# Self-attention's row maxima in pairs of heads on the two halves of the array, from the three leading products, with equal column pieces

## The chip, the core and the metric

The kernel runs on one core of one Trainium2 chip. The metric is the device time of one execution in microseconds (us), the median of the runs taken. Engines are named as in the profile: PE is TensorE's matmul stream, PEld its weight loads, DVE is VectorE, ACT is ScalarE, POOL is GpSimd, SP is SyncE, whose queue issues nearly all DMAs here.

## What is computed

The program is a whole block of several layers; the change is in one of them, a self-attention with a global token in front (here cut to what matters):

```python
def _L1_attn_ref(x, global_token, qkv_w, proj_w, proj_b):
    B, S, C = x.shape                 # 4, 1024, 256; 16 heads of 16
    scale = D ** (-0.5)
    xg = jnp.concatenate([g, x], axis=1)
    N = S + 1
    qkv = (xg @ qkv_w.T).reshape(B, N, 3, H, D)
    blk = jnp.arange(N) // 64
    mask = blk[:, None] >= blk[None, :]
    attn = jnp.einsum('bhqd,bhkd->bhqk', q, k) * scale
    attn = jnp.where(mask[None, None], attn, -jnp.inf)
    attn = jax.nn.softmax(attn, axis=-1)
    out = jnp.einsum('bhqk,bhkd->bhqd', attn, v)
    return out[:, 1:, :].reshape(...) @ proj_w.T + proj_b
```

The softmax needs one number for each query and head, the row's maximum over the keys that the mask lets through. It is subtracted from the scores before the exponential; any number near it would do as well, since it cancels between the sum and the values.

## The kernel before

**Tiles.** Queries and keys come as three bfloat16 parts each (high, middle, low), written to memory by the stage before, `self_attention_inputs`. `AttentionTiles` holds, for four heads at a time (R = 4), the tiles `qs` and `ks` with 113 rows: six products of parts with 16 rows each (`Q_ROWS`, `K_ROWS`: high by high, high by middle, middle by high, middle by middle, high by low, low by high), 16 rows for the mask, and one row for the shift, where `ks` is 1 and `qs` holds minus the maximum. One matmul over all 113 rows gives masked and shifted scores (L2156); one over the first 112 gives masked scores without the shift (L2138). `masks` (L1750 to L1754) fills the mask rows of the four buffers s once, `loads` (L1756 to L1763) the product rows for each turn. Both are issued on SP, the masks at the start of `self_attention_inputs` behind its first two input loads (L1809), the first loads in its last pair of steps, ahead of that step's stores (L1829 to L1831).

**Turns.** With 4 batches of 16 heads there are 16 turns of four heads; a loop over batches holds four turns (s = 0 to 3), and the last four stand behind it. Turn n computes scores, exponentials and values for its heads, and PE also issues in it the maxima of turn n+1.

**Maxima.** `m_units` cuts the maxima into units: for each of 8 tiles of 128 queries w = min(128 t + 192, 1024) keys, two heads in one unit where w is at most 512, else one head with two matmuls (512 and the rest); a last unit takes the global key for the four heads (L2133). That is 27 units over two PSUM buffers `ps_m` of two banks. DVE reduces each to minus its maximum (L2106, L2108, L2110), joins the global key (L2113), PE transposes the 32 columns (`turn_neg`, L2145), DVE casts them (L2116), and one DMA on SP writes them to the shift row (`neg_back_in`, L2035). The next turn of PE waits for that DMA.

**Order on PE.** It is written out: `pieces` lists the scores of four heads for a key tile (two, then two) and the values of the key tile before (L2170: float32, four heads in four 32-column tiles of the array), and the table `m_until` sets how many units of maxima are issued after each piece, in proportion to its columns (`SPREAD` = 0.9: all units are out at nine tenths of the turn; `NEG_AFTER` = 1: the transpose follows one piece behind the last unit). ACT takes the exponential of each score tile (L2089) out of three PSUM buffers `ps_x`.

Of the kernel before, what the change touches and what calls it, by code (L numbers as in the profile page):

```python
# [1946 lines left out]
def self_attention(nc, tiles, oT, sums, ident):  # L1947
# [3 lines left out]

    with ExitStack() as ctx:
        pl = Pools(nc, ctx, "sa")
        R, KM, loads = tiles.R, tiles.KM, tiles.loads
# [6 lines left out]
        negx = pl.sb("negx", [P, R])  # L1961
# [548 lines left out]
```

## Time and profile before

| what | value |
| --- | --- |
| time, median of 3 runs | 2360.14 us (2358.6 to 2369.43) |
| the profiled execution | 2368.04 us, of which its span is 2366.3 us |
| PE busy | 1982.5 us (84% of the span) |
| PE weight loads busy | 1192.0 us (50%) |
| DVE busy | 1331.7 us (56%) |
| ACT busy | 884.0 us (37%) |
| POOL busy | 546.0 us (23%) |
| granted TensorE clock, mean | 0.871 of full speed |
| DMA | 200.42 MB, mean 85 GB/s |

The shares of busy time are means over stages that have different limits. Self-attention's main part is the longest stage; the maxima's matmuls are one group of 832 in the costliest groups, 223.3 us at L2138, beside 238.5 us of scores at L2156 and 206.7 us of values at L2170. A busy PE is a PE with matmuls under way; what a matmul costs is read from the starts of neighbours.

### The profile page before, as it was taken

What the parts mean: (1) busy time and instruction counts of PE and PEld (TensorE: products, weight loads), DVE (VectorE), ACT (ScalarE), POOL (GpSimd) and SP (SyncE); (2) the same over time, 40 slices, a digit from 0 to 9 for tenths busy, and PEclk for the clock granted to TensorE, in tenths of its full rate; (3) what the DMA queues carried; (4) which work ended last, traced back from release to release, by engine and by line L of the source; (5) the groups of instructions that cost most, each with busy time, mean ns of one, the idle gap of its engine ahead of it and who ended that gap; (6) DMA issues with size and microseconds to landing.
All of it is one profiled execution on the core that took longest, in us unless ns stands there. A gap on an engine that the chain in (4) does not pass through costs nothing. (4 is left out here: it accounts for less than half of the span.)

```text
span 2366.3 us, 35670 instructions
## 1 busy us (share of the span) xinstructions
PE 1982.5 (84%) x11472; PEld 1192.0 (50%) x11472; DVE 1331.7 (56%) x2184; ACT 884.0 (37%) x1846; POOL 546.0 (23%) x487
## 2 busy tenths in 40 slices
PE   7968999949999999949689889899995758776597
PEld 4543434438887888845423333333332434444486
DVE  2335667645653444754476666667651546887344
ACT  1101333326443444212236666566662004333243
POOL 0001544420073002743110000000001216666000
PEclk8766989969999999979869988999997669888799
DMA  2223123233264333535874453544302330110221
GB/s 78 80 66 116 40 69 94 70 108 112 71 210 141 103 106 103 162 112 156 226 95 60 52 70 50 65 55 55 42 11 71 121 94 23 41 40 18 75 71 54
DMA packets 193924, 200.42 MB, mean 85 GB/s; under 512 B 41909, under 2 KB 168713, under 8 KB 193509
## 3 DMA queue, kind: packets, MB, share of 16 engines
q1 hardware_dynamic: 183652, 172.09, 30.5%
q0 software_dynamic: 6656, 16.80, 2.3%
q10 hardware_dynamic: 3456, 9.44, 1.3%
q8 instruction: 97, 1.59, 0.3%
q14 instruction: 63, 0.51, 0.1%
HBM read 121.45 MB, written 76.69 MB: 84 GB/s over the span
## 5 line engine op out<-in xcount | busy, mean ns | idle before, releaser
L2089 ACT ACTIVATE sa_pT<-sa_ps_x 128x512 f32<-128x512 f32 (+4 forms) x832 | 346.3, 472 | 221.5 <-PE sa_ps_x L2156 212.9
L2110 DVE TENSOR_REDUCE sa_neg<-sa_ps_m 128x1 f32<-128x576 f32 (+4 forms) x320 | 314.6, 1008 | 67.2 <-PE sa_ps_m L2138 63.1
L2156 PE MATMUL sa_ps_x<-sl_qs,sl_ks 113*128 113x512 bf16 (+4 forms) x832 | 238.5, 345 | 27.2 <-ACT sa_pT L2089 9.1
L2138 PE MATMUL sa_ps_m<-sl_ks,sl_qs 112*128 112x512 bf16 (+3 forms) x832 | 223.3, 356 | 28.1 <-DMA sa_ident<-in_ident 20.1
L2170 PE MATMUL sa_ps_o<-sa_pT,sa_v 128*32 128x256 f32 (+9 forms) x3072 | 206.7, 342 | 4.7 <-ACT sa_pT L2089 1.6
L2138 PEld LDWEIGHTS sa_ps_m<-sl_ks,sl_qs 112*128 112x128 bf16 x832 | 69.0, 104 | 170.8 <-issue 72.0
L2108 DVE TENSOR_REDUCE sa_neg<-sa_ps_m 128x2 f32<-128x384 f32 (+2 forms) x96 | 77.2, 824 | 121.3 <-PE sa_ps_m L2138 121.2
L2156 PEld LDWEIGHTS sa_ps_x<-sl_qs,sl_ks 113*128 113x128 bf16 x832 | 73.7, 102 | 134.2 <-ACT sa_pT L2089 69.6
L2069 POOL COPY sa_v<-sl_vin 128x576 f32<-128x576 f32 x16 | 10.7, 669 | 484.4 <-DMA sl_vin<-values 484.0
L1447 PE MATMUL ff_ps_h<-ff_xS_high,ff_w_high 128*128 128x512 f32 x256 | 103.6, 405 | 9.3 <-DVE ff_xS_low L1199 9.2
L2170 PEld LDWEIGHTS sa_ps_o<-sa_pT,sa_v 128*32 128x32 f32 (+1 forms) x3072 | 62.2, 109 | 82.5 <-issue 75.1
L1062 POOL DMA_INDIRECT sorted_in<-ff_xr,ff_slot x64 | 67.3, 1052 | 154.9 <-DVE ff_slot L1271 133.6
L1447 PE MATMUL ff_ps_h<-ff_xS_low,ff_w_high 128*128 128x512 f32 x256 | 102.1, 399 | 0.0
L1447 PE MATMUL ff_ps_h<-ff_xS_high,ff_w_low 128*128 128x512 f32 x256 | 101.7, 397 | 0.0
L758 PE MATMUL xa_ps_s<-xa_kblk,xa_qT 128*128 (+1 forms) x128 | 80.7, 716 | 15.7 <-ACT xa_qT L597 9.7
L565 POOL TENSOR_TENSOR xa_e<-xa_e,xa_top 128x1024 f32<-128x1024 f32 x32 | 60.9, 1903 | 142.8 <-DVE xa_top L714 142.8
L1070 POOL DMA_INDIRECT ff_late<-sorted_out,ff_slot x44 | 46.1, 1047 | 204.2 <-DMA sorted_out<-ff_late 192.1
L1364 DVE TENSOR_TENSOR ff_silu<-ff_silu,ff_ps_h 128x256 f32<-128x256 f32 x71 | 29.9, 422 | 103.7 <-ACT ff_silu L1168 103.7
L758 PE MATMUL xb_ps_s<-xb_kblk,xb_qT 128*128 (+1 forms) x128 | 67.7, 657 | 24.3 <-ACT xb_qT L599 20.9
L626 ACT ACTIVATE xa_e<-xa_e 128x1024 f32<-128x1024 f32 x32 | 33.8, 1056 | 139.2 <-POOL xa_e L565 139.2
L626 ACT ACTIVATE xb_e<-xb_e 128x1024 f32<-128x1024 f32 x32 | 33.8, 1057 | 135.3 <-POOL xb_e L565 135.3
L565 POOL TENSOR_TENSOR xb_e<-xb_e,xb_top 128x1024 f32<-128x1024 f32 x32 | 61.2, 1911 | 92.5 <-DVE xb_top L714 92.5
(320 smaller groups left out, 4380.0 us busy)
## 6 DMA issues: line engine op xcount, KB each, us to landing
sl_ks<-keys SPq DMA_DIRECT2D x96, 128.1 KB
sl_qs<-queries SPq DMA_DIRECT2D x96, 128.0 KB
sorted_in<-xa_zero SPq DMA_DIRECT2D x8, 1152.0 KB, 5.6
ff_late<-sorted_in SPq DMA_DIRECT2D x71, 128.0 KB, 2.2
sorted_out<-ff_late SPq DMA_DIRECT2D x71, 128.0 KB, 1.7
ff_xr<-rows SPq DMA_DIRECT2D x16, 512.0 KB, 4.8
ff_late<-in_ff_up ACTq DMA_DIRECT2D x12, 512.0 KB, 4.1
queries<-si_parts SPq DMA_DIRECT2D x24, 256.0 KB
```

The costliest lines, as they stand in the source:

```text
L565: pool.tensor_tensor(e[:, s], e[:, s], top[:, s].to_broadcast([P, NH, S2]), ALU.subtract).then_inc(shifted, 1)
L626: act.activation(e[:, s], e[:, s], ACT.Exp).then_inc(exped, 1)
L758: last = pe.matmul(ps_s[s % 2][:, c], qT[:, p, c, tile], keys, start=True, stop=not first)
L1062: pool.indirect_dma_start(xs, bass.IndirectOffsetOnAxis(slot[:, j, n:n + 1], 0), xr[:, g % 2, t], None).then_inc(scattered[g % 2], 16)
L1070: pool.indirect_dma_start(back[c % 3][:, t, j], None, ys, bass.IndirectOffsetOnAxis(slot[:, j, n:n + 1], 0)).then_inc(gathered[c % 3], 16)
L1447: last = pe.matmul(ps_h[n % 2][:, m], w12[a][:, i, k, m * HID + c * P:m * HID + (c + 1) * P], xS[b][:, k], start=k == 0 and s == 0, stop=k ...
L2089: act.activation(pT[:, k % 2, g, 0:hi - lo], ps_x[:, (x_after[k] + g) % NB_X, 0:hi - lo], ACT.Exp, scale=0.25).then_inc(exped, 1)
L2108: dve.tensor_reduce(neg[:, gs[0]:gs[1] + 1, t], buf[:, :, 0:w], axis=AX.X, op=ALU.max, negate=True).then_inc(m_done, 1)
L2110: dve.tensor_reduce(neg[:, gs[0], t:t + 1], buf[:].rearrange("p a n -> p (a n)")[:, 0:w], axis=AX.X, op=ALU.max, negate=True).then_inc(m_d ...
L2138: last = pe.matmul(ps_m[i % 2][:, a + j, 0:hi - lo], qs[0:KM, s, g, t * P:(t + 1) * P], ks[0:KM, s, g, lo:hi], start=True, stop=True)
L2156: last = pe.matmul(to[:, 0:hi - lo], ks[:, s, g, c * P:(c + 1) * P], qs[:, s, g, lo:hi], start=True, stop=True)
L2170: last = pe.matmul(ps_o[32 * g:32 * g + 32, 512 - w + a:512 - w + z], v4[0:rows, s, c, g], pT[0:rows, k % 2, g, a:z], start=k == first_of[ ...
```

## The change

The maxima come from the three leading products alone (48 rows) and the 16 mask rows, 64 rows in all. For heads 0 and 1 of a turn these stand in rows 0 to 63 of the tiles, for heads 2 and 3 in rows 64 to 127, and the other three products (and for heads 2 and 3 further rows of zeros) in the other half. A unit is now a pair of heads (q and q + 2), one on each half of the array, issued one behind the other into the two banks of a PSUM buffer. Columns are cut into equal pieces: whole up to 512, else two halves (2 x 288, 2 x 352, 2 x 416, 2 x 480, 2 x 512). There are 26 such units and one for the global key. The scores use rows 0 to 112 for heads 0 and 1 and rows 0 to 127 for heads 2 and 3. DVE keeps three minima for each query, head and tile (`neg3`, set to 3e38 at the start) and joins them in one reduce of 96 numbers. The shift rows are written by two DMAs. Each product is loaded by two DMAs of two heads in place of one of four; the masks take 28 DMAs in place of 8.

```diff
     R = 4
     Q_ROWS, K_ROWS = (0, 0, 1, 1, 0, 2), (0, 1, 0, 1, 2, 0)
-    KR = len(Q_ROWS) * HD
     NBLK = 16
-    KM = KR + NBLK
-    N_MASKS = 16 * 2
-    N_LOADS = 16 * (2 * len(Q_ROWS) + 2)
+    HALF = P // 2
+    LEAD = 3
+    N_MASKS = 16 * 7
+    N_LOADS = 16 * (4 * len(Q_ROWS) + 2)
...
-        self.qs = ctx.enter_context(nc.sbuf_tensor("sl_qs", [self.KM + 1, R, R, S], BF16))
-        self.ks = ctx.enter_context(nc.sbuf_tensor("sl_ks", [self.KM + 1, R, R, N1 + 3], BF16))
+        self.qs = ctx.enter_context(nc.sbuf_tensor("sl_qs", [P, R, R, S], BF16))
+        self.ks = ctx.enter_context(nc.sbuf_tensor("sl_ks", [P, R, R, N1 + 3], BF16))
...
+    def of_lead(self, g):
+        return slice(0, self.HALF) if g < 2 else slice(self.HALF, P)
+    def of_all(self, g):
+        return slice(0, self.shift_row(0) + 1) if g < 2 else slice(0, P)
+    def shift_row(self, r):
+        return (self.HALF if r == 0 else 0) + self.LEAD * HD
...
     def masks(self, sp):
+        n, at = self.NBLK, self.LEAD * HD
         for s in range(self.R):
-            sp.dma_start(self.qs[self.KR:self.KM, s], self.mask_q[:, None, :].to_broadcast([self.NBLK, self.R, S])).then_inc(self.loaded[s], 16)
-            sp.dma_start(self.ks[self.KR:self.KM + 1, s, :, 0:N1],
-                         self.mask_k[:, None, :].to_broadcast([self.NBLK + 1, self.R, N1])).then_inc(self.loaded[s], 16)
+            for r in range(2):
+                heads, lead, rest = slice(2 * r, 2 * r + 2), r * self.HALF + at, (1 - r) * self.HALF + at
+                used = 1 if r == 0 else n
+                sp.dma_start(self.qs[lead:lead + n, s, heads], self.mask_q[0:n, None, :].to_broadcast([n, 2, S])).then_inc(self.loaded[s], 16)
+                sp.dma_start(self.ks[lead:lead + n, s, heads, 0:N1], self.mask_k[0:n, None, :].to_broadcast([n, 2, N1])).then_inc(self.loaded[s], 16)
+                sp.dma_start(self.ks[rest:rest + used, s, heads, 0:N1],
+                             self.mask_k[n:n + used, None, :].to_broadcast([used, 2, N1])).then_inc(self.loaded[s], 16)
+            sp.dma_start(self.qs[at:at + n, s, 2:4], self.mask_q[n:2 * n, None, :].to_broadcast([n, 2, S])).then_inc(self.loaded[s], 16)
     def loads(self, sp, b, s, start=False):
         for j, (zq, zk) in enumerate(zip(self.Q_ROWS, self.K_ROWS)):
-            sp.dma_start(self.qs[HD * j:HD * (j + 1), s], self.q_v[zq, s, b]).then_inc(self.loaded[s], 16)
-            sp.dma_start(self.ks[HD * j:HD * (j + 1), s, :, 0:N1], self.k_v[zk, b, s]).then_inc(self.loaded[s], 16)
+            for r in range(2):
+                heads = slice(2 * r, 2 * r + 2)
+                row = self.HALF * (r if j < self.LEAD else 1 - r) + HD * (j % self.LEAD)
+                sp.dma_start(self.qs[row:row + HD, s, heads], self.q_v[zq, s, b][:, heads]).then_inc(self.loaded[s], 16)
...
         neg = pl.sb("neg", [P, R, CH])
-        negx = pl.sb("negx", [P, R])
+        neg3 = pl.sb("neg3", [P, 3, 2, 2, CH])
         negT = pl.sb("negT", [R * CH, 2, P], BF16)
...
         m_units = []
         for t in range(CH):
             w = min(P * t + 192, S)
-            m_units += [((g, g + 1), t, w) for g in range(0, R, 2)] if w <= 512 else [((g,), t, w) for g in range(R)]
-        m_units.append((tuple(range(R)), CH, 1))
+            cuts = (0, w) if w <= 512 else (0, w // 2, w)
+            m_units += [(q, t, z, cuts[z], cuts[z + 1]) for z in range(len(cuts) - 1) for q in range(2)]
+        m_units.append((None, CH - 1, 2, S, N1))
...
-        m_work = [len(gs) * w + 120 for gs, t, w in m_units]
+        m_work = [hi - lo + 120 for q, t, z, lo, hi in m_units]
...
         def neg_back_in(sp, n_copied, s, k):
             sp.wait_ge(m_done, 1 + n_copied * NR)
-            sp.dma_start(qs[KM:KM + 1, s].rearrange("o g (i t) -> o (g i) t", t=P), negT[:, s % 2]).then_inc(neg_back[s % 2], 16)
+            for r in range(2):
+                row = tiles.shift_row(r)
+                sp.dma_start(qs[row:row + 1, s, 2 * r:2 * r + 2].rearrange("o g (i t) -> o (g i) t", t=P),
+                             negT[2 * CH * r:2 * CH * (r + 1), s % 2]).then_inc(neg_back[s % 2], 16)
...
-                    if t == CH:
-                        dve.tensor_reduce(negx[:], buf[:, 0, 0:R, None], axis=AX.X, op=ALU.max, negate=True).then_inc(m_done, 1)
-                    elif len(gs) == 2:
-                        dve.tensor_reduce(neg[:, gs[0]:gs[1] + 1, t], buf[:, :, 0:w], axis=AX.X, op=ALU.max, negate=True).then_inc(m_done, 1)
+                    if q is None:
+                        dve.tensor_reduce(neg3[:, z, :, :, t], buf[:, :, 0:2, None], axis=AX.X, op=ALU.max, negate=True).then_inc(m_done, 1)
                     else:
-                        dve.tensor_reduce(neg[:, gs[0], t:t + 1], buf[:].rearrange("p a n -> p (a n)")[:, 0:w], axis=AX.X, op=ALU.max,
-                                          negate=True).then_inc(m_done, 1)
+                        dve.tensor_reduce(neg3[:, z, :, q, t], buf[:, :, 0:hi - lo], axis=AX.X, op=ALU.max, negate=True).then_inc(m_done, 1)
                 dve.wait_ge(m_done, 1 + n * NR + NM)
-                dve.tensor_tensor(neg[:, :, CH - 1], neg[:, :, CH - 1], negx[:], ALU.min).then_inc(neg_done, 1)
+                dve.tensor_reduce(neg[:].rearrange("p g t -> p (g t)"), neg3[:].rearrange("p z r q t -> p (r q t) z"), axis=AX.X,
+                                  op=ALU.min).then_inc(neg_done, 1)
                 dve.wait_ge(m_ready, 1 + n * NR + NR)
-                dve.wait_ge(neg_back[s % 2], 1 + reused * 16)
+                dve.wait_ge(neg_back[s % 2], 1 + reused * 32)
                 dve.tensor_copy(negT[:, s % 2], ps_m[NM % 2][0:R * CH, 0, 0:P]).then_inc(m_done, 1)
+            dve.memset(neg3[:], 3e38).then_inc(neg_set, 1)
+            dve.wait_ge(neg_set, 2)
...
-                gs, t, w = m_units[i]
+                q, t, z, lo, hi = m_units[i]
                 pe.wait_ge(m_done, 1 + n * NR + i - 1 if i or type(n) is not int or n else 1)
-                for a, g in enumerate(gs):
-                    if t == CH:
-                        last = pe.matmul(ps_m[i % 2][:, 0, a:a + 1], qs[0:KM, s, g, S - P:S], ks[0:KM, s, g, S:N1],
-                                         start=True, stop=True)
-                        continue
-                    for j, lo in enumerate(range(0, w, 512)):
-                        hi = min(lo + 512, w)
-                        last = pe.matmul(ps_m[i % 2][:, a + j, 0:hi - lo], qs[0:KM, s, g, t * P:(t + 1) * P], ks[0:KM, s, g, lo:hi],
-                                         start=True, stop=True)
+                for g in range(R) if q is None else (q, q + 2):
+                    rows, a = tiles.of_lead(g), g % 2 if q is None else 0
+                    last = pe.matmul(ps_m[i % 2][:, g // 2, a:a + hi - lo], qs[rows, s, g, t * P:(t + 1) * P], ks[rows, s, g, lo:hi],
+                                     start=True, stop=True)
...
-                        last = pe.matmul(to[0:1, g:g + 1], ks[:, s, g, S:N1], qs[:, s, g, S - 1:S], start=True, stop=True)
+                        rows = tiles.of_all(g)
+                        last = pe.matmul(to[0:1, g:g + 1], ks[rows, s, g, S:N1], qs[rows, s, g, S - 1:S], start=True, stop=True)
                 else:
-                    last = pe.matmul(to[:, 0:hi - lo], ks[:, s, g, c * P:(c + 1) * P], qs[:, s, g, lo:hi], start=True, stop=True)
+                    rows = tiles.of_all(g)
+                    last = pe.matmul(to[:, 0:hi - lo], ks[rows, s, g, c * P:(c + 1) * P], qs[rows, s, g, lo:hi], start=True, stop=True)
...
                 ahead = not (tail and s == R - 1)
-                pe.wait_ge(neg_back[s % 2], 1 + (b * 2 + s // 2) * 16 + 16)
+                pe.wait_ge(neg_back[s % 2], 1 + (b * 2 + s // 2) * 32 + 32)
```

On PE, the opening of a turn before (ps_x are the scores, ps_m the maxima; the shape is the output's):

```order
L2156 MATMUL sa_ps_x<-sl_qs,sl_ks 128x512 x2
L2130 ISA
L2138 MATMUL sa_ps_m<-sl_ks,sl_qs 128x192 x2
L2156 MATMUL sa_ps_x<-sl_qs,sl_ks 128x512
L2130 REGISTER_ALU
L2138 MATMUL sa_ps_m<-sl_ks,sl_qs 128x192 x2
L2151 REGISTER_ALU
L2156 MATMUL sa_ps_x<-sl_qs,sl_ks 128x512
L2151 REGISTER_ALU
L2156 MATMUL sa_ps_x<-sl_qs,sl_ks 128x512
L2130 REGISTER_ALU
L2138 MATMUL sa_ps_m<-sl_ks,sl_qs 128x320 x2
```

The same opening of a turn with the change:

```order
L2178 MATMUL sa_ps_x<-sl_qs,sl_ks 128x512 x2
L2155 ISA
L2158 MATMUL sa_ps_m<-sl_ks,sl_qs 128x192 x2
L2178 MATMUL sa_ps_x<-sl_qs,sl_ks 128x512
L2171 REGISTER_ALU
L2178 MATMUL sa_ps_x<-sl_qs,sl_ks 128x512
L2155 REGISTER_ALU
L2158 MATMUL sa_ps_m<-sl_ks,sl_qs 128x192 x2
L2171 REGISTER_ALU
L2178 MATMUL sa_ps_x<-sl_qs,sl_ks 128x512
L2171 REGISTER_ALU
L2178 MATMUL sa_ps_x<-sl_qs,sl_ks 128x512
```

The maxima's pieces stand at nearly the same places between the scores, each now a pair on 64 rows where it was two matmuls on 112 rows.

On SP, the input loads and masks in the stage before, as they were (sl_qs and sl_ks are the tiles of queries and keys, the shape is the destination's); the last two rows stand four times:

```order
L1806 DMA si_wv<-in_sa_wv 128x512
L1806 DMA si_gt<-in_sa_global 128x2
L1809 DMA si_xr<-rows 128x4x256 x2
L1752 DMA sl_qs<-in_mask_q 16x4x1024
L1753 DMA sl_ks<-in_mask_k 17x4x1025
```

And now; the last seven rows, for one of the four buffers, stand four times:

```order
L1825 DMA si_wv<-in_sa_wv 128x512
L1825 DMA si_gt<-in_sa_global 128x2
L1828 DMA si_xr<-rows 128x4x256 x2
L1766 DMA sl_qs<-in_mask_q 16x2x1024
L1767 DMA sl_ks<-in_mask_k 16x2x1025
L1768 DMA sl_ks<-in_mask_k 1x2x1025
L1766 DMA sl_qs<-in_mask_q 16x2x1024
L1767 DMA sl_ks<-in_mask_k 16x2x1025
L1768 DMA sl_ks<-in_mask_k 16x2x1025
L1770 DMA sl_qs<-in_mask_q 16x2x1024
```

Four times two DMAs became four times seven, none on 17 rows; the input load of the third step (L1809 before, L1828 now) stands behind all of them on this queue.

## Rows read from the trace of the kernel before

**Rows 1.** Stretches: span, us, busy by engine (count), PEclk, DMA share, GB/s.
```profile
1065.00:1082.00 17.00, 16.31 (x50) 9.62 (x49) 3.96 (x6) 4.56 (x8) 12.30 (x19) 0.77 0.25 42
1088.40:1092.00 3.60, 0.01 (x1) 0.01 (x1) 0.69 (x1) 0.56 (x1) 0.96 (x2) 1.00 0.75 259
1092.00:1098.10 6.10, 6.10 (x25) 5.14 (x26) 0.69 (x1) 1.09 (x2) 0.00 (x0) 0.72 0.51 150
1158.00:1166.00 8.00, 6.52 (x24) 4.08 (x22) 4.36 (x8) 1.47 (x3) 2.44 (x4) 1.00 1.10 126
1184.60:1213.80 29.20, 21.58 (x57) 3.94 (x57) 24.58 (x29) 0.00 (x0) 3.83 (x4) 0.50 0.52 65
1213.80:1766.40 552.60, 503.41 (x4575) 193.21 (x4575) 374.10 (x435) 344.18 (x827) 9.37 (x14) 0.93 0.44 55
```

**Rows 2.** PE's waits, 1213.8 to 1766.4: total us, times, longest us.
```profile
PE sa_ps_m L2145 <- DVE sa_neg L2113: 11.1, 15, 0.8
PE sa_ps_x L2156 <- issue: 8.1, 3, 4.1
```

**Rows 3.** Timeline of PE in a turn: start us, us, instruction, shapes.
```profile
1300.62 0.38 PE L2156 MATMUL sa_ps_x<-sl_qs,sl_ks 113*128 113x512 bf16 x1
1300.93 0.64 PE L2170 MATMUL sa_ps_o<-sa_pT,sa_v 128*32 128x256 f32 x8
1301.50 0.39 PE L2138 MATMUL sa_ps_m<-sl_ks,sl_qs 112*128 112x512 bf16 x1
```

**Rows 4.** Timeline of PE in the first layer, full clock.
```profile
56.42 0.81 PE L345 MATMUL la_ps_y<-la_wo,la_oT 65*128 65x256 f32 x3
57.16 0.37 PE L376 MATMUL la_ps_a<-la_qT,la_kT 64*128 64x128 f32 x1
```

**Rows 5.** Timeline of PE in a turn, at half clock.
```profile
1327.53 0.74 PE L2138 MATMUL sa_ps_m<-sl_ks,sl_qs 112*128 112x320 bf16 x2
1328.20 0.93 PE L2170 MATMUL sa_ps_o<-sa_pT,sa_v 128*32 128x512 f32 x4
```

**Rows 6.** Stretches of one turn, columns as in rows 1.
```profile
1434.70:1441.50 6.80, 6.64 (x46) 3.23 (x50) 2.01 (x4) 5.32 (x13) 0.00 (x0) 0.50 0.25 42
1441.50:1472.20 30.70, 28.59 (x289) 10.74 (x285) 22.96 (x26) 18.14 (x48) 0.67 (x1) 1.00 0.51 62
```

**Rows 7.** Stretches of the stage xa, columns as in rows 1.
```profile
202.40:226.30 23.90, 23.34 (x24) 5.99 (x24) 7.57 (x8) 2.11 (x2) 5.71 (x3) 0.50 0.07 22
226.30:229.70 3.40, 3.40 (x11) 2.10 (x10) 2.60 (x3) 1.20 (x2) 0.07 (x1) 0.50 0.00 0
229.70:233.00 3.30, 3.30 (x8) 0.88 (x6) 2.08 (x3) 1.06 (x1) 2.90 (x2) 0.99 0.01 2
```

**Rows 8.** Timeline of PE in the stage xa.
```profile
204.93 2.07 PE L761 MATMUL xa_ps_s<-xa_bias,xa_posf 2*128 2x512 f32 x2
206.93 2.08 PE L758 MATMUL xa_ps_s<-xa_kblk,xa_qT 128*128 128x512 f32 x2
...
226.96 1.97 PE L738 MATMUL xa_ps_g<-xa_ident,xa_xr 128*128 128x128 f32 x8
```

**Rows 9.** Groups of DVE by form: count, busy us, mean ns, idle before.
```profile
L2110 DVE TENSOR_REDUCE sa_neg<-sa_ps_m 128x1 f32<-128x960 f32 x64 | 73.9, 1158 | 12.8 <-PE sa_ps_m L2138 11.1
...
L2108 DVE TENSOR_REDUCE sa_neg<-sa_ps_m 128x2 f32<-128x896 f32 x32 | 33.4, 1088 | 11.2 <-PE sa_ps_m L2138 11.2
```

**Rows 10.** Timeline of SP's queue, the maxima's way back.
```profile
1320.67 0.54 SPq L2035 DMA_DIRECT2D sl_qs<-sa_negT  x1
```

**Rows 11.** Timeline of SP's queue, the first loads.
```profile
1155.68 0.43 SPq L1758 DMA_DIRECT2D sl_qs<-queries  x1
1156.15 0.43 SPq L1759 DMA_DIRECT2D sl_ks<-keys  x1
```

**Rows 12.** Timeline of SP's queue, masks and the third input load.
```profile
1067.88 6.97 SPq L1752 DMA_DIRECT2D sl_qs<-in_mask_q  x1
...
1075.30 5.62 SPq L1809 DMA_DIRECT2D si_xr<-rows  x1
```

More of the change, by code:

```diff
@@ L1748, in __init__ @@
         self.v_l = v[:, S:N1].rearrange("b o (s f) -> b s o f", f=R * HD)
+    def of_lead(self, g):
[4 more added lines that the diff above has]
+        return (self.HALF if r == 0 else 0) + self.LEAD * HD
     def masks(self, sp):
+        n, at = self.NBLK, self.LEAD * HD
         for s in range(self.R):
-            sp.dma_start(self.qs[self.KR:self.KM, s], self.mask_q[:, None, :].to_broadcast([self.NBLK, self.R, S])).then_inc(self.loaded[s], 16)
-            sp.dma_start(self.ks[self.KR:self.KM + 1, s, :, 0:N1],
-                         self.mask_k[:, None, :].to_broadcast([self.NBLK + 1, self.R, N1])).then_inc(self.loaded[s], 16)
+            for r in range(2):
[6 more added lines that the diff above has]
+            sp.dma_start(self.qs[at:at + n, s, 2:4], self.mask_q[n:2 * n, None, :].to_broadcast([n, 2, S])).then_inc(self.loaded[s], 16)
     def loads(self, sp, b, s, start=False):
         for j, (zq, zk) in enumerate(zip(self.Q_ROWS, self.K_ROWS)):
-            sp.dma_start(self.qs[HD * j:HD * (j + 1), s], self.q_v[zq, s, b]).then_inc(self.loaded[s], 16)
-            sp.dma_start(self.ks[HD * j:HD * (j + 1), s, :, 0:N1], self.k_v[zk, b, s]).then_inc(self.loaded[s], 16)
+            for r in range(2):
+                heads = slice(2 * r, 2 * r + 2)
+                row = self.HALF * (r if j < self.LEAD else 1 - r) + HD * (j % self.LEAD)
+                sp.dma_start(self.qs[row:row + HD, s, heads], self.q_v[zq, s, b][:, heads]).then_inc(self.loaded[s], 16)
+                sp.dma_start(self.ks[row:row + HD, s, heads, 0:N1], self.k_v[zk, b, s][:, heads]).then_inc(self.loaded[s], 16)
         if start:
@@ L1953, in self_attention @@
         pl = Pools(nc, ctx, "sa")
-        R, KM, loads = tiles.R, tiles.KM, tiles.loads
+        R, loads = tiles.R, tiles.loads
         qs, ks, vin, loaded = tiles.qs, tiles.ks, tiles.vin, tiles.loaded
@@ L2013, in self_attention @@
         neg_back, stored = pl.pair("neg_back"), pl.pair("stored")
-        names = ("consts", "zeroed", "v_done", "m_ready", "m_done", "neg_done", "x_ready", "exped", "pv_done", "o_copied")
-        consts, zeroed, v_done, m_ready, m_done, neg_done, x_ready, exped, pv_done, o_copied = (pl.sem(n) for n in names)
+        names = ("consts", "zeroed", "v_done", "m_ready", "m_done", "neg_set", "neg_done", "x_ready", "exped", "pv_done", "o_copied")
+        consts, zeroed, v_done, m_ready, m_done, neg_set, neg_done, x_ready, exped, pv_done, o_copied = (pl.sem(n) for n in names)
         n_masks, n_loads = tiles.N_MASKS, tiles.N_LOADS
@@ L2487, in arrays_of @@
     own = np.arange(1, 17)[:, None]
-    a["mask_q"] = bf16_bits(np.where(own > (np.arange(S)[None] + 1) // 64, f(-2.0 ** 80), f(0.0)))
-    a["mask_k"] = bf16_bits(np.concatenate([np.where(own == np.arange(N1)[None] // 64, f(1.0), f(0.0)), np.ones((1, N1), f)], 0))
+    late = np.where(own > (np.arange(S)[None] + 1) // 64, f(-2.0 ** 80), f(0.0))
+    a["mask_q"] = bf16_bits(np.concatenate([late, np.zeros((16, S), f)], 0))
+    mine = np.where(own == np.arange(N1)[None] // 64, f(1.0), f(0.0))
+    a["mask_k"] = bf16_bits(np.concatenate([mine, np.ones((1, N1), f), np.zeros((15, N1), f)], 0))
     head = np.arange(NH)[:, None, None] == (np.arange(D) // HD).reshape(KC, P)[None]
```

2 lines of the change are left out of this document (1 added, 1 removed).

## The prediction

> **What bounds the kernel now.** I read the page first, for the stretches by clock, then the table of stretches for each stage, then TensorE's waits, then its order of time. Self-attention's main part is the fifteen turns from 1213.8 to 1766.4 us: TensorE (PE) is busy for 503.41 of 552.60 us at a mean granted clock of 0.93, VectorE for 374.10, ScalarE for 344.18 [rows 1]. One turn is 552.60 / 15 = 36.8 us. PE's own waits there are short: 11.1 and 8.1 us in the two largest groups, over all fifteen turns [rows 2]. So PE ends most steps, and the maxima (L2138) are a part of what it must issue.
>
> But a busy PE is more than columns. One turn has 18,464 columns of scores, as many column times for the values (float32 in four passes, four heads side by side) and 20,224 of maxima: 57,152 in all, 23.8 us at 2.4 GHz. The rest has two sources that the rows show. First, a **change of array shape** (128 rows by 128 columns for scores and maxima, 128 by 32 for the values) costs time. A score of 512 columns (0.213 us) starts at 1300.62, the values behind it at 1300.93: 0.10 us beyond the columns; their 0.427 us of columns take 0.57 until L2138 starts, 0.14 beyond [rows 3]. Full to 64-row shape is seen too: three L345 matmuls of 256 columns in float32 (0.64 us) are followed by the 64-row L376 after 0.74 [rows 4]. At 1.2 GHz two maxima of 320 columns (0.533 us) are followed by values after 0.67, so a change costs 0.134 [rows 5]. The program has 43 changes in a turn: 43 x 0.095 = 4.1 us. Second, the **clock** falls to 1.2 GHz near the boundary between turns, where PE waits and its matmuls are short, and returns: half clock for the 6.8 us from 1434.7, full for the next 30.7 [rows 6]. Over fifteen turns a mean of 0.93 costs about 0.07 x 36.8 = 2.6 us a turn. What is left, 36.8 - 23.8 - 4.1 - 2.6 = 6.3 us, is waiting, most of it at a turn's end.
>
> **The change part by part.**
>
> *Maxima in pairs, rows 0-63 and 64-127.* 20,224 columns of maxima become 10,112 pair columns if the pair runs together: 4.2 us saved a turn at 2.4 GHz, 8.4 at 1.2. That pairs overlap is not in this trace; four 32-column tiles do, since eight matmuls of 256 columns and two passes end in one busy group of 0.64 us [rows 3]. The Trainium skill, "TensorE: Matmul & The Clock Gate", section "Part 3: Packing small matmuls — row/col tiling", says that matmuls in distinct row groups run together, but gives 3.07 times for four tiles, which no run here shows; by that, two tiles would keep some 65% of the columns in place of 50%, 1.3 us more a turn at 2.4 GHz as an estimate from that page. I take the full overlap; no overlap is the bound on the other side (a rival below).
>
> *More changes of shape.* The 26 pairs stand where the maxima stood, between scores and values, but now in a third shape. Counted along the built order of one turn, 43 changes become 78. The 35 more cost 35 x 0.095 = 3.3 us at 2.4 GHz (bounds 0.09 and 0.14 [rows 3, 4]: 3.2 to 4.9) and 35 x 0.134 = 4.7 at 1.2. So at an unchanged clock PE gains 4.2 - 3.3 = 0.9 us a turn, and some 0.3 goes to starting the second of 26 pairs. The expected halving is nearly all spent on shape.
>
> *The clock.* This decides. Prologue maxima run at 0.50 [rows 1], so turn 0 starts at 1.2 GHz. Today every turn's opening is scores and maxima in one shape, back to back, and the clock is back after 6.8 us of it [rows 6]. After the change the same opening is two scores, change, pair, change, two scores: 0.427 x 2 + 0.134 + 0.160 + 0.134, over 0.26 us in each 1.28 without a column. The nearest stretch in the trace is 202.4 to 226.3 us: there PE hardly waits (23.34 of 23.90 us busy) and issues two 128-row and two 2-row float32 matmuls in turn; two take 2.00 us, from 204.93 to 206.93, for 1.71 us of columns, and the clock stays at 0.50 for the whole 24 us. It returns behind a stretch with eight L738 of one shape, from 226.96 on [rows 7, 8]. Self-attention after the change loses more per microsecond to shape than that stretch, in all of its opening. I therefore take it that the clock does not come back in these turns. Against it: one of the two shapes there has only 2 rows, and the pairs have 128 between them; that is why the forecast gets no more than 0.58.
>
> A turn at 1.2 GHz: scores 18,464 / 1.2 = 15.4 us, values 15.4, pairs 8.4, changes 78 x 0.134 = 10.5, sum 49.7. Waits shrink, since VectorE's (374.10 / 15 = 24.9 us) and ScalarE's (22.9) work hides easily in 50; I take half of the 6.3, bounds 1 and 6.3: 52.9 us. Fifteen turns: 793 against 552.6, **+241** (bounds +208 and +288).
>
> *VectorE.* As many reduces over as many columns: 2 x 448 take 1088 ns now and 960 in one row 1158 [rows 9], which is one rate; so 0. The last step, a reduce of 96 numbers in place of two of 4 and 32, adds under 0.1 us a turn on the way to the transpose, inside the bounds of the waits; the memset is once.
>
> *The way of the maxima back.* One DMA (0.54 us to issue [rows 10]) becomes two, both awaited by the next turn. +0.3 us a turn (0 to 0.55); inside the same bounds. Behind it on SP's queue are eight stores and the loads, 26 issues in place of 14: 12 x 0.47 = 5.6 us more per turn, which ends long before the next 37 us boundary: 0.
>
> *Loads in the stage before.* The first loads (12 issues, 0.47 us from one to the next [rows 11], become 24) stand ahead of stores on SP's queue from 1151, +5.6 us of issue; but the 16 DMA engines are full there (share 1.10 [rows 1]), so the stores would wait anyway: 0, bound +5.6.
>
> *Masks.* Eight mask DMAs become 28, with 1.59 in place of 1.08 MB. Now the fourth mask_q issue holds SP for 6.97 us and the next input load for 5.62 [rows 12], while from 1065 to 1082 the DMA engines are busy for only 0.25 [rows 1]: a few engines are full, not all. PE waits 3.6 us for that input (1088.4 to 1092.0), and the clock drops behind the wait (0.72 for 6.1 us, 1.7 us lost) [rows 1]. mask_k now moves 17 rows at a time; the new pieces have 16 rows (or 1), which divide evenly over 16 engines. I take the stall as gone: -5 us. Bounds: -5.4, and +16 if the input came later with the bytes (47% of the 35 us from 1057 to 1092). *Prologue:* VectorE fills 24.58 of its 29.20 us [rows 1]; at most 0.5 saved.
>
> Sum on the profiled execution (2368.0 us, its span and 1.7 around it): 2368.0 - 5 - 0.5 + 241 = 2603.5. The median of the runs shown is 2360.1, 0.33% lower; so **2595 us**, own range 2550 to 2650.
>
> **The rivals.**
> 1. *The clock comes and goes.* The Trainium skill, "TensorE: Matmul & The Clock Gate", section "A second HAM failure mode: psum-queue depth-cycling", says that a PE that often idles briefly between groups of matmuls makes the clock oscillate between both levels. The trace holds one level for 24 us instead [rows 7]. As a mechanism here: each turn starts at 1.2 GHz and returns halfway, in a stretch with longer runs of one shape (three scores and a large values group near the second half). A turn at full clock after the change is 36.8 - 0.9 + 0.3 + 0.3 = 36.5; halfway between that and 52.9 is 44.7, +7.9 x 15 = 118: 2480, 2473 on the median's scale.
> 2. *The clock returns as now.* Then 15 x -0.3 - 5.5 = -10: about 2350, within 0.5% or just over it. For it: at full clock the xa stage keeps 0.99 behind 229.7 although it changes shape as before [rows 7], so what counts is the return alone, and one long run could bring it.
> 3. *The other side, faster:* the change between full and 64-row shape is free inside one data type. Then the clock returns as now and 4.2 us go each turn, of which VectorE's 24.9 of 36.8 us lets perhaps 60% through: -38 - 5.5: 2317 on the median's scale. It decides if a pair starts within 0.03 us of a score's last column; L345 to L376 speaks against it, both float32 [rows 4].
> 4. *Pairs do not overlap* (the change doesn't do what it says). No columns saved and 35 changes paid: +3.3 a turn at full clock, 2405; at 1.2 GHz 8.4 more a turn than forecast, 2720.
>
> **How the numbers follow.** The forecast 0.58, rival 1 0.17, rival 2 0.10, rival 3 0.09, rival 4 0.06. The range 2400 to 2655 holds the forecast, rival 1 and half of rival 4, some 0.78; rivals 2 and 3 are left out. A difference of 0.5% (12 us) is about what a measurement can tell from none. Faster: rival 3 and a third of rival 2, 0.12. Within 0.5%: the rest of rival 2, 0.07. Slower: 0.81.
>
> **What would show it.** Right: PEclk 0.5 across the fifteen turns, scores of 512 columns 0.43 us apart, pairs starting within 0.03 us of each other, turns of 51 to 55 us, VectorE idle half the time, no wait for the input at 1088. Wrong on the clock: digits of 9 in PEclk there. Wrong on the changes: a pair behind a score at once. Wrong on the masks: PE's wait for si_xr as long as now or longer.

## The result, and the profile after

The changed kernel takes 2348.71 us (median of 11 runs, 2343.25 to 2354.43); the kernel before, on the same chips, 2358.96 us (11 runs). The ratio is 0.9948 (0.9926 to 0.9971): 10 to 12 us faster, a gain of half a percent that the interval just sets apart from none, not the 10% loss that was forecast. The profiled execution took 2351.67 us. Below are the fifteen turns, from the first transpose of a turn's minima to the last, in the kernel before and now ([rows 1] begin where the first scores do), then for the change one turn's opening, the rest of that turn, and a stretch of the stage ahead of the turns:

```profile
1210.80:1762.80 552.00, 501.34 (x4528) 191.83 (x4529) 374.10 (x435) 342.22 (x818) 9.37 (x14) 0.93 0.44 56
1204.00:1749.20 545.20, 493.64 (x4527) 155.88 (x4527) 372.58 (x435) 344.50 (x818) 9.34 (x14) 0.89 0.28 56
1311.70:1318.50 6.80, 5.71 (x50) 1.86 (x48) 1.12 (x2) 4.32 (x13) 0.00 (x0) 0.50 0.24 42
1318.50:1346.40 27.90, 25.76 (x246) 8.03 (x245) 23.41 (x26) 18.18 (x42) 0.67 (x1) 1.00 0.32 68
1088.40:1092.00 3.60, 3.60 (x21) 2.94 (x20) 1.29 (x3) 1.59 (x3) 1.22 (x2) 1.00 1.04 327
```

A turn takes 545.2 / 15 = 36.35 us where it took 36.80. The clock falls at each turn's end and is back after 6.8 us in most turns, as in [rows 6]; it does not stay down. Its mean fell from 0.93 to 0.89: time at half clock is 2 x (1 - mean) x length, 2 x 0.07 x 552.0 = 77 us before, 2 x 0.11 x 545.2 = 120 us now (the clock has two digits here, so each such figure is good to about 5 us). The last line is the stretch in which PE waited for its input in [rows 1]: now PE is busy in all of it.

PE's timeline where the clock comes back (start, us, instruction, shapes):

```profile
1243.05 1.03 PE L2178 MATMUL sa_ps_x<-sl_qs,sl_ks 113*128 113x512 bf16 x2
1244.02 0.34 PE L2158 MATMUL sa_ps_m<-sl_ks,sl_qs 64*128 64x192 bf16 x2
1244.29 1.03 PE L2178 MATMUL sa_ps_x<-sl_qs,sl_ks 128*128 128x512 bf16 x2
1245.26 0.34 PE L2158 MATMUL sa_ps_m<-sl_ks,sl_qs 64*128 64x192 bf16 x2
1245.53 1.03 PE L2178 MATMUL sa_ps_x<-sl_qs,sl_ks 113*128 113x512 bf16 x2
1246.50 0.45 PE L2158 MATMUL sa_ps_m<-sl_ks,sl_qs 64*128 64x320 bf16 x2
1246.88 0.60 PE L2178 MATMUL sa_ps_x<-sl_qs,sl_ks 128*128 128x512 bf16 x2
```

This is the opening that the prediction described: two scores, change of shape, pair, change. Yet behind three rounds of it two scores take 0.54 us (1246.88 to 1247.42) where they took 0.97.

PE's timeline at the end of a turn, where the clock falls:

```profile
1309.13 0.20 PE L2158 MATMUL sa_ps_m<-sl_ks,sl_qs 64*128 64x1 bf16 x4 [0.53 <-DVE sa_neg L2133]
1309.26 0.53 PE L2192 MATMUL sa_ps_o<-sa_pT,sa_v 128*32 128x193 f32 x8
1310.70 0.28 PE L2165 MATMUL sa_ps_m<-sa_ident,sa_neg 128*32 128x128 f32 x1 [0.90 <-DVE sa_neg L2135]
1310.81 0.34 PE L2178 MATMUL sa_ps_x<-sl_qs,sl_ks 113*128 113x129 bf16 x2
...
1314.79 1.03 PE L2178 MATMUL sa_ps_x<-sl_qs,sl_ks 113*128 113x512 bf16 x2 [1.05 <-DMA sl_qs<-sa_negT]
```

PE waits 0.90 us for VectorE's last minima, goes through thin pieces (129, 64, 1 columns), and in some turns waits again, for the way back. The three waits that matter, over the fifteen turns, with VectorE's last step by form:

```profile
PE sa_ps_m L2165 <- DVE sa_neg L2135: 13.7, 15, 1.3
PE sa_ps_m L2158 <- DVE sa_neg L2133: 7.9, 15, 0.5
PE sa_ps_x L2178 <- DMA sl_qs<-sa_negT: 7.4, 7, 3.1
```

```profile
L2135 DVE TENSOR_REDUCE sa_neg<-sa_neg 128x32 f32<-128x96 f32 x15 | 3.9, 261 | 0.5
```

SP's queue where the long mask issues of [rows 12] stood:

```profile
1072.72 0.42 SPq L1770 DMA_DIRECT2D sl_qs<-in_mask_q  x1
1073.27 0.39 SPq L1828 DMA_DIRECT2D si_xr<-rows  x1
```

By place, in the two profiled executions: the first transpose of minima came 6.8 us sooner (1210.8 to 1204.0), the fifteen turns took 6.8 us less, and what lies behind them 2.9 us less; nothing there was changed. That part takes 597 to 606 us in the traces of this document, so a few us of a difference between medians can come from it alone.

### The profile page after: what moved, and what is told of

Same layout as the page of the kernel before. It is cut to its first block and busy times, and to the rows that moved or that the text cites. A ratio compares the mean times of both kernels' runs of the same rounds, so it can differ in the third digit from the quotient of the medians.

```text
span 2349.8 us, 36117 instructions
## 1 busy us (share of the span) xinstructions
PE 1964.9 (84%) x11472; PEld 1154.5 (49%) x11472; DVE 1329.4 (57%) x2185; ACT 886.0 (38%) x1846; POOL 546.0 (23%) x487
## 5 line engine op out<-in xcount | busy, mean ns | idle before, releaser
L2133 DVE TENSOR_REDUCE sa_neg<-sa_ps_m 128x2 f32<-128x576 f32 (+7 forms) x416 | 386.4, 966 | 166.7 <-PE sa_ps_m L2158 163.8
L2178 PE MATMUL sa_ps_x<-sl_qs,sl_ks 113*128 113x512 bf16 (+9 forms) x832 | 244.2, 356 | 26.5 <-ACT sa_pT L2114 9.2
L2192 PE MATMUL sa_ps_o<-sa_pT,sa_v 128*32 128x256 f32 (+9 forms) x3072 | 212.5, 353 | 2.1 <-ACT sa_pT L2114 0.8
L2158 PE MATMUL sa_ps_m<-sl_ks,sl_qs 64*128 64x288 bf16 (+8 forms) x896 | 152.0, 345 | 42.3 <-DMA sa_ident<-in_ident 20.3
L2158 PEld LDWEIGHTS sa_ps_m<-sl_ks,sl_qs 64*128 64x128 bf16 x896 | 41.4, 94 | 223.1 <-DVE sa_neg L2133 124.1
L2178 PEld LDWEIGHTS sa_ps_x<-sl_qs,sl_ks 113*128 113x128 bf16 (+1 forms) x832 | 61.2, 99 | 145.7 <-ACT sa_pT L2114 83.5
L626 ACT ACTIVATE xa_e<-xa_e 128x1024 f32<-128x1024 f32 x32 | 33.8, 1056 | 139.0 <-POOL xa_e L565 139.0
L626 ACT ACTIVATE xb_e<-xb_e 128x1024 f32<-128x1024 f32 x32 | 33.8, 1057 | 136.4 <-POOL xb_e L565 136.4
L761 PE MATMUL xa_ps_s<-xa_bias,xa_posf 2*128 (+1 forms) x128 | 82.6, 728 | 0.0
```

The costliest lines, as they stand in the source:

```text
L626: act.activation(e[:, s], e[:, s], ACT.Exp).then_inc(exped, 1)
L761: last = pe.matmul(ps_s[s % 2][:, c], posf[:, p, tile], b, start=False, stop=True)
L2133: dve.tensor_reduce(neg3[:, z, :, q, t], buf[:, :, 0:hi - lo], axis=AX.X, op=ALU.max, negate=True).then_inc(m_done, 1)
L2158: last = pe.matmul(ps_m[i % 2][:, g // 2, a:a + hi - lo], qs[rows, s, g, t * P:(t + 1) * P], ks[rows, s, g, lo:hi], start=True, stop=True)
L2178: last = pe.matmul(to[:, 0:hi - lo], ks[rows, s, g, c * P:(c + 1) * P], qs[rows, s, g, lo:hi], start=True, stop=True)
L2192: last = pe.matmul(ps_o[32 * g:32 * g + 32, 512 - w + a:512 - w + z], v4[0:rows, s, c, g], pT[0:rows, k % 2, g, a:z], start=k == first_of[ ...
```

## The experiments

The spread is `SPREAD`, the share of a turn over which maxima are issued. "Against before" is the ratio with its 95% interval. Half clock is worked out as above from each run's own stretch.

| run | median, us | against before | turns, us | half clock, us |
| --- | --- | --- | --- | --- |
| masks alone | 2351.21 | 0.9956 (0.9943 to 0.9969) | 551.4 | 88 |
| same half | 2481.52 | 1.0549 (1.0507 to 1.0591) | 673.8 | 296 |
| units in twos | 2368.95 | 1.0040 (1.0024 to 1.0055) | 565.8 | 158 |
| change, spread 0.8 | 2300.31 | 0.9746 (0.9730 to 0.9762) | 496.4 | 30 |
| before and masks, 0.8 | 2326.72 | 0.9864 (0.9841 to 0.9886) | 522.7 | 21 |
| change, 0.7 | 2364.32 | 1.0016 (1.0001 to 1.0031) | 556.7 | 134 |
| opening without maxima | 2353.48 | 0.9973 (0.9956 to 0.9990) | 547.5 | 120 |
| same half, 0.8 | 2368.21 | 1.0030 (1.0001 to 1.0058) | 551.4 | 33 |
| 0.9, late transpose | 2345.11 | 0.9933 (0.9906 to 0.9960) | 539.3 | 86 |
| 0.8, four DMAs back | 2311.86 | 0.9805 (0.9782 to 0.9829) | 504.4 | 40 |
| 0.7, late transpose | 2321.29 | 0.9829 (0.9787 to 0.9871) | 515.4 | 41 |
| 0.8, early transpose | 2333.30 | 0.9895 (0.9872 to 0.9918) | 529.1 | 63 |

**Masks alone** (on the kernel before).

```diff
-sp.dma_start(ks[KR:KM + 1, s, :, 0:N1], mask_k[:, None, :]...)
+sp.dma_start(ks[KR:KM, s, :, 0:N1], mask_k[0:NBLK, None, :]...)
+sp.dma_start(ks[KM:KM + 1, s, :, 0:N1], mask_k[NBLK:NBLK + 1, None, :]...)
```

> The kernel before with one edit: each mask_k DMA of 17 rows becomes one of 16 rows and one of 1 row; the rest is as before. Theory (the gain of the change lies mostly outside the turns, columns saved being spent on changes of shape and clock): PE's wait for the input at 1088 us, 3.7 us, goes, the four long issues on SP go, the stage ends about 5 us sooner, the whole run is 4 to 5 us faster than before (ratio 0.998); the turns stay at 36.8 us. Rival (the masks matter little, the gain is in the turns): the wait stays, 0 to -1 us.

SP's queue, and PE's wait for the third input load, in that stage:

```profile
1064.36 0.61 SPq L1755 DMA_DIRECT2D sl_ks<-in_mask_k  x1
1068.39 0.39 SPq L1811 DMA_DIRECT2D si_xr<-rows  x1
```

```profile
PE si_ps_x L1925 <- DMA si_xr<-rows: 2.5, 1, 2.5
```

The long issues are gone; a wait of 2.5 us is left. The first transpose comes 4.3 us sooner and the turns stay at 36.8. By its runs it gains 10 us (7 to 13). Its profiled execution is 11.6 us shorter than the one before, but 6.6 us of that lie behind the turns, where the programs are the same. Within the intervals the masks alone are worth as much as the whole change.

**Same half** (on the change): the unit's heads become `(2 * q, 2 * q + 1)`, with the banks and the minima's places to match.

> The changed kernel, but a unit's two heads are 2q and 2q+1, which lie on the same half of the array, so that the two matmuls can't run together; shapes, pieces, counts and changes of shape are as in the change. Theory (the halves do overlap and PE ends most steps): 10,112 columns more a turn, 4.2 us at 2.4 GHz, 4.7 at the mean clock of 0.89, so 60 to 71 us over fifteen turns, 2410 to 2420 us, or some 50 over before. Rival A (the halves hardly overlap): no change, 2349. Rival B (a turn is ended by the chain at its end, not by PE's columns): under +20.

It costs 133 us against the change, double the columns' price, because the clock answers too. One whole turn:

```profile
1332.80:1390.80 58.00, 55.20 (x306) 12.05 (x306) 25.63 (x29) 23.18 (x55) 0.67 (x1) 0.56 0.18 38
```

A turn spent nearly all at half clock, as the prediction expected it of the change, does exist, in four turns of the fifteen here (34 to 55 us at half clock); the one difference from the change is that the pairs don't overlap.

**Units in twos** (on the change).

```diff
+m_until = [m if m == NM else m // 2 * 2 for m in m_until]
```

> The changed kernel, with units of maxima issued two behind each other (the table of shares rounded down to even numbers): 18 changes of tile a turn fewer on PE, as many columns. Theory (the changes of shape eat the saved columns, 0.098 us each): 18 x 0.098 = 1.8 us a turn less, -27 us over fifteen turns, less what PE then waits for VectorE behind each two; -12 to -27 us against the change, about 2325 to 2337. Rival B (the chain at a turn's end decides): within 4 us of the change. Rival C (VectorE's two buffers decide): +5 or more.

Rival C: fewer changes, but PE waits for VectorE's two buffers, and the clock falls further. PE's largest wait in the turns, 7.9 us in the change:

```profile
PE sa_ps_m L2159 <- DVE sa_neg L2134: 33.1, 60, 0.7
```

**Spread 0.8** (on the change).

```diff
-SPREAD, NEG_AFTER = 0.9, 1
+SPREAD, NEG_AFTER = 0.8, 1
```

> The changed kernel with the maxima spread over 0.8 of a turn in place of 0.9, so that VectorE's last minima, the transpose and the way back start sooner. Theory (besides columns and shape, a turn pays for waits at its end: 13.7 us for the transpose and 7.4 for the way back over fifteen turns, and for the half clock that follows them): these two waits shrink to a third, -14 us, and more if the clock then stays up in some turns; VectorE's 24.9 us of minima must fit in 0.8 x 36 = 29. Rival C (VectorE's two buffers decide): PE waits for minima instead, +5 to +15 us.

The gain is 48 us against the change, three times what was expected of the two waits. In the stretch of all fifteen turns PE's idle time fell from 51.6 to 31.8 us, and its busy time, for the same matmuls, by 29 us. That stretch, one turn, and the end of the turn before the transpose:

```profile
1198.00:1694.40 496.40, 464.55 (x4507) 154.50 (x4507) 368.15 (x435) 338.23 (x814) 9.34 (x14) 0.97 0.28 62
1230.50:1262.60 32.10, 30.86 (x306) 10.49 (x306) 24.53 (x29) 22.53 (x55) 0.67 (x1) 1.00 0.35 68
```

```profile
1257.43 0.39 PE L2178 MATMUL sa_ps_x<-sl_qs,sl_ks 113*128 113x512 bf16 x1
1257.75 0.39 PE L2158 MATMUL sa_ps_m<-sl_ks,sl_qs 64*128 64x512 bf16 x2
1258.07 0.82 PE L2178 MATMUL sa_ps_x<-sl_qs,sl_ks 113*128 113x512 bf16 x3
...
1261.28 0.21 PE L2158 MATMUL sa_ps_m<-sl_ks,sl_qs 64*128 64x1 bf16 x4
1261.41 1.07 PE L2192 MATMUL sa_ps_o<-sa_pT,sa_v 128*32 128x512 f32 x8
1262.56 0.28 PE L2165 MATMUL sa_ps_m<-sa_ident,sa_neg 128*32 128x128 f32 x1
```

The transpose now stands behind values of 512 columns, and PE hardly waits for it (0.08 us pass from the values' end to its start). Twelve of the fifteen turns run at full clock throughout. With 90 us less at half clock the busy time is 29 us shorter, so the half clock had cost about a third of its length. The first rows give the prices: score to pair 0.32 us, 0.213 of columns and 0.11 for the change of shape; pair to score the same 0.32, so two matmuls of 512 columns took the time of one.

**Before and masks, spread 0.8**: the same edit on the run of the masks alone.

> The kernel before with the masks in 16-row and 1-row pieces (as in the run of the masks alone) and the maxima spread over 0.8 of a turn in place of 0.9: no pairs, six products, 43 changes of shape. Theory (the waits at a turn's end pull the clock down in both kernels; with them gone each kernel shows its own turn, and the pairs' turn of 32.0 us is shorter than the 34.3 to 34.5 that the kernel before has in its turns at full clock): turns of 34.4 us except at the loop's edges, 13 x -2.4 = -31 us against the masks alone, about 2320, so that the pairs are worth some 20 us at this spread. Rival A (the pairs are worth nothing anywhere, the spread is all): 2300, as the change at 0.8. Rival B (the kernel before is bound by PE's columns, its waits don't go): 2345 to 2351.

All fifteen turns, one turn, and the transpose at a turn's end:

```profile
1202.80:1725.50 522.70, 477.17 (x4508) 182.07 (x4509) 371.23 (x435) 337.02 (x814) 9.34 (x14) 0.98 0.46 59
1271.50:1305.30 33.80, 31.63 (x305) 12.18 (x306) 24.73 (x29) 22.43 (x55) 0.67 (x1) 1.00 0.50 65
```

```profile
1303.65 1.06 PE L2172 MATMUL sa_ps_o<-sa_pT,sa_v 128*32 128x512 f32 x8
1305.30 0.28 PE L2147 MATMUL sa_ps_m<-sa_ident,sa_neg 128*32 128x128 f32 x1 [0.59 <-DVE sa_neg L2115]
```

The theory holds, with 33.8 us a turn: at this spread the rest of the change, the pairs above all, is worth 2326.7 - 2300.3 = 26 us, 1.7 us a turn.

**Spread 0.7** (on the change, `SPREAD` alone).

> The changed kernel with the maxima spread over 0.7 of a turn. Theory (at 0.8 the waits at a turn's end are gone, so nothing is left to gain there, while VectorE's 24.9 us of minima no longer fit in 0.7 x 32 = 22.4): PE waits for minima 2 to 3 us a turn more, +10 to +45 us against 0.8, 2310 to 2345. Rival (earlier is still better): 2285 to 2300.

It lost 64 us against 0.8, more than expected, and mostly not for VectorE's density, as the run at 0.7 with a late transpose shows below: the transpose landed behind a single score, so that PE waited 1.04 us for it. All fifteen turns, and PE's timeline at a transpose:

```profile
1199.70:1756.40 556.70, 502.61 (x4484) 160.34 (x4484) 361.89 (x435) 335.34 (x806) 9.34 (x14) 0.88 0.25 55
```

```profile
1264.73 0.39 PE L2178 MATMUL sa_ps_x<-sl_qs,sl_ks 113*128 113x512 bf16 x1
1266.17 0.28 PE L2165 MATMUL sa_ps_m<-sa_ident,sa_neg 128*32 128x128 f32 x1 [1.04 <-DVE sa_neg L2135]
1266.28 0.82 PE L2178 MATMUL sa_ps_x<-sl_qs,sl_ks 113*128 113x512 bf16 x3
...
1269.21 0.50 PE L2178 MATMUL sa_ps_x<-sl_qs,sl_ks 128*128 128x385 bf16 x1 [0.53 <-ACT sa_pT L2114]
```

The clock is down 2.3 us behind that start, although three scores of 512 columns follow the transpose (a score of 385 columns then takes 0.50 us in place of 0.34).

**Opening without maxima** (on the change).

```diff
-share = sum(work[:i + 1]) / (sum(work) * SPREAD) * sum(m_work)
+share = sum(work[6:i + 1]) / (sum(work) * SPREAD - sum(work[:6])) * sum(m_work)
```

> The changed kernel (spread 0.9), with no maxima among the first six pieces of a turn (six scores stand behind each other) and the same maxima over the rest. It tests the premise of the prediction, that changes of shape in the opening hold the clock down. If they do: the clock is back sooner than in the change (3.4 us in place of 6.8 in most turns), half-clock time over the fifteen turns falls from 121 to about 70 us, some -20 us. If they don't: 6.8 us as now, and PE loses what VectorE's denser minima cost, 0 to +10 us.

Half clock stays at 120 us: changes of shape in the opening do not hold the clock down here. (The profiled execution took 2335.81 us, well under its median. It was ahead by 17.6 us at the first transpose, nearly all of it in layers that the edit does not touch, so only its stretch of turns is read.)

**Same half, spread 0.8**: both edits.

> The changed kernel at a spread of 0.8 with a unit's two heads on the same half of the array, so that they can't run together; 10,112 columns more a turn, else the same. Theory (columns and changes of shape add up, at full clock): turns of 32.0 + 4.2 = 36.2 us, +55 to +63 us, 2355 to 2363 if the clock stays up; if it falls as it did with the same edit at 0.9, above 2400. Rival (a turn at 0.8 is bound by VectorE, not by PE): 2300 to 2315.

One turn's stretch, and a unit of 512 columns on PE's timeline:

```profile
1280.50:1315.90 35.40, 34.53 (x306) 10.79 (x306) 25.42 (x29) 22.56 (x55) 0.67 (x1) 1.00 0.25 62
```

```profile
1310.66 0.60 PE L2158 MATMUL sa_ps_m<-sl_ks,sl_qs 64*128 64x512 bf16 x2
1311.20 0.82 PE L2178 MATMUL sa_ps_x<-sl_qs,sl_ks 113*128 113x512 bf16 x3
```

The theory holds for the turns: the overlap is worth 35.4 - 32.1 = 3.3 us a turn at full clock (3.7 of PE's busy time). The pair takes 0.54 us in place of 0.32. The median is 5 us above what was expected.

**0.9, late transpose** (on the change, `NEG_AFTER = 5`).

> The changed kernel at its own spread of 0.9, with the transpose five pieces behind the last unit of maxima in place of one: PE has work while VectorE finishes the last minima, but the way back starts later. Theory (PE's wait of 0.9 us for the transpose, among the thin pieces at a turn's end, pulls the clock down): the wait falls to 0.1 to 0.3 us; half-clock time over the fifteen turns falls well under 121 us, unless the later way back makes a wait of its own at the opening; 2315 to 2340. Rival (the thin pieces alone, or the way back alone, do it): half-clock time stays at 110 us or more, within 6 us of 2349 or later by the way back.

A miss: the way back is late instead, as PE's timeline shows.

```profile
1274.62 0.28 PE L2165 MATMUL sa_ps_m<-sa_ident,sa_neg 128*32 128x128 f32 x1 [0.16 <-DVE sa_neg L2135]
...
1277.80 0.60 PE L2178 MATMUL sa_ps_x<-sl_qs,sl_ks 113*128 113x512 bf16 x2 [1.24 <-DMA sl_qs<-sa_negT]
```

PE hardly waits for the transpose now (0.16 us), yet the clock still falls in each turn, at this other wait or at the loop's edge, for 3.4 us in most turns in place of 6.8.

**0.8, four DMAs back** (on spread 0.8, `neg_back_in` with one DMA a head, waits of 64).

> The changed kernel at a spread of 0.8 with the way back of the maxima cut into four DMAs of one head each (from two of two heads): two more issues of some 0.55 us on SP, so the shift rows land about 1.1 us later, and PE waits some 1 us at each turn's opening, where it waited 0.0 to 0.1; nothing else changes. Theory 1 (any wait of about 1 us near the thin pieces pulls the clock down): half clock in nearly all turns, +1 us of wait and +3 us of clock a turn, 2350 to 2365. Theory 2 (a wait at the opening does not count, only that for the transpose): +1 us a turn, 2312 to 2318.

Inconclusive on its question: the wait came out at 0.2 to 0.3 us in most turns, since some slack was there, and the clock stayed. Of the two turns inside the loop that waited 1.2 to 1.3 us at the opening one fell to half clock and one did not.

**0.7, late transpose** (`SPREAD = 0.7`, `NEG_AFTER = 5`).

> The changed kernel at a spread of 0.7 with the transpose five pieces behind the last unit (one in the run at 0.7, where PE waited 1.04 us for it and every turn fell to half clock). Theory (that wait, not VectorE, cost the run at 0.7 its 64 us): the wait goes, the clock stays up, turns of 32 to 33 us, 2295 to 2320. Rival (VectorE is too dense at 0.7): 2345 to 2365.

The wait for the transpose is gone, most turns run at full clock, and 43 of the 64 us are back (1 us short of the range that was expected):

```profile
1197.00:1712.40 515.40, 459.85 (x4451) 156.32 (x4496) 361.95 (x435) 334.44 (x808) 9.38 (x14) 0.96 0.29 60
```

It was the wait, and through the clock: against the run at 0.7 PE's idle time is the same (54.1 and 55.6 us), and its busy time is 43 us shorter with 93 us less at half clock. A turn takes 33.1 us, not 32.0; PE waits more for VectorE and ScalarE there.

**0.8, early transpose** (`SPREAD = 0.8`, `NEG_AFTER = 0`).

> The changed kernel at a spread of 0.8, with the transpose right behind the last unit, ahead of the wide values (512 columns) in place of behind them: PE waits some 1.3 us for VectorE's last minima where it waited 0.08; columns, pieces and the rest are the same. Theory (the wait for the transpose pulls the clock down): half clock in nearly every turn, +1.2 us of wait and +3 us of clock a turn, 2345 to 2365. Rival (the wait alone costs its length): +1.2 us a turn, 2312 to 2320.

Between both: PE waits 1.07 us in each turn, and the clock falls in most of them, for 3.4 us. PE's timeline at the transpose, where the values of 512 columns take 1.69 us, the clock falling under way, in place of 1.07:

```profile
1409.72 0.20 PE L2158 MATMUL sa_ps_m<-sl_ks,sl_qs 64*128 64x1 bf16 x4
1411.00 0.28 PE L2165 MATMUL sa_ps_m<-sa_ident,sa_neg 128*32 128x128 f32 x1 [1.07 <-DVE sa_neg L2135]
1411.27 1.69 PE L2192 MATMUL sa_ps_o<-sa_pT,sa_v 128*32 128x512 f32 x8
```

The 33 us against spread 0.8 are in the traces 23 us more of PE's idle time, 15 x 1.0 of it this wait, and 9.5 us more of busy time with some 33 us more at half clock.

## Why the prediction was wrong

**The clock: the step that failed.** "I therefore take it that the clock does not come back in these turns." It came back after 6.8 us in most of them: the mean clock was 0.89 where 0.50 was forecast, and a turn took 36.35 us, not 52.9. The stretch from which this was argued [rows 7, 8] alternates with matmuls of 2 rows; the pairs use all 128 rows between them, and the prediction had named that difference and set it aside. Which property of that stretch kept its clock down is open; no run here isolates it. With the opening cleared of maxima nothing changed, so changes of shape there don't hold the clock down. Where it falls, and so how much of a turn runs at half clock, is set at the end of the turn by PE's wait for the transpose, or for the way back where that comes later. The wait for the transpose was 0.76 us before, with three turns that never fell; the join of 96 numbers takes 261 ns where the last step took 166, and the wait is 0.90, with no such turn; that the longer join made this difference is argued, since no run changes the join alone. Taking the wait away (spread 0.8; 0.7, late transpose) and putting it back (early transpose) show the wait as the cause. What wait, in which surroundings, is enough was not settled: before, waits of nearly the same length (0.68 to 0.76 us) left three turns alone and not the others.

**Columns and shape: right in size.** The forecast was 4.2 us saved, 3.3 us paid, 0.9 us net a turn at full clock. PE's busy time in a turn at full clock fell from 31.63 to 30.86, by 0.8. One by one: overlap 34.53 - 30.86 = 3.7 (4.2 forecast), the 35 changes, if they are all of the difference, 34.53 - 31.63 = 2.9 (3.3 forecast, 0.083 each). The overlap was full: the rows show half of the columns, 0.213 us for a pair. An estimate from the Trainium skill's figure for four tiles ("TensorE: Matmul & The Clock Gate", "Part 3: Packing small matmuls — row/col tiling") would have left 65%, so the measurement decides. The Trainium skill, "TensorEngine Tiling (Array Packing)", section "Key Properties", says that a change of tiling mode drains the engine; the 0.11 us beyond the columns from score to pair fit this. What was missed is that PE's waits fell as well at full clock, from 33.80 - 31.63 = 2.2 to 32.10 - 30.86 = 1.2 us a turn, where +0.3 was forecast. The prediction's 6.3 us of waiting a turn was a remainder of its sum, and too large: by [rows 1] PE was idle for 552.60 - 503.41 = 49.2 us, 3.3 us a turn.

**Where the gain went.** At the spread of 0.8, with the masks cut on both sides, the change takes 12.6 us of PE's busy time and 13.7 us of its idle time away, 26 us in the turns. At 0.9 it takes 7.7 us of busy time away and adds 0.9 us of idle time: 6.8 us. So of the 19 us that are missing 15 are waiting and 5 are busy time. In two comparisons above, 90 and 93 us at half clock went with 29 and 43 us of busy time; at that price the 43 us more at half clock would be 14 to 20 us here, more than the 5 that show, so how the clock and the waits share the 19 us was not separated. Rival 2's time of 2350 was met by luck, by these larger amounts against each other, not by the small terms that it named.

**Masks: right.** -5 forecast; PE reaches the first maxima 4.6 us sooner (1184.64 to 1180.04). The issue behind a DMA of 17 rows held SP for 6.97 us [rows 12], and in the change, with 16 rows, none of them takes over 0.73. The Trainium skill, "DMA: Bandwidth & Descriptors", section "Why a DMA increments its semaphore by 16 and not by 1", says that the number of DMA engines used is the largest up to 16 that divides the slowest dimension of both sides, which for 17 rows is one. The issue times fit this. *Prologue:* at most 0.5 forecast; 26.1 us became 23.9.

**Loads and the way back.** The doubled loads cost nothing that shows. The two DMAs back add to the waits at the opening, but the clock is down ahead of that wait in most turns.

## What to carry to other kernels

Before a cut in TensorE's columns is priced, find out where the clock falls and which wait stands ahead of it: here most of a gain of 26 us was hidden by waits at a turn's end and 43 us more at half clock, and one number in the order of issue, which puts wide work between the last minima and their transpose, brought both out (2300.3 us, 2.5% under before). A narrow matmul that needs another array shape than its neighbours pays about 0.1 us on each side, so halving a 0.2 us matmul gains little: here 0.8 us of PE's busy time a turn, where the overlap alone saved 3.7. Setting the pairs two behind each other to save changes lost more to waits for VectorE's two buffers. A clock argument by analogy needs a test: the stretch that this one leaned on lost time to changes of shape as these turns do, differed in the rows used, and its clock behaved otherwise.

## What the runs showed that was not expected

With a wait of 0.76 to 1.07 us for the transpose, once in a turn of 33 to 37 us, the clock fell for 3.4 or 6.8 us in most turns; with 0.59 us, behind values of 512 columns, no turn away from the loop's edges fell (before and masks, 0.8). At the loop's edge PE waits 3.7 to 5.5 us for issue in every version and 7 to 17 us at half clock lie around it: two turns of 40 us beside turns of 32 at spread 0.8, 16 us that none of these runs touched.
